# Which rows of product 0 take their row sums from loads of A by rows: 2, 4 and 6 in place of 3, 5 and 7

**Profiler page.** How to read it: one execution, slowest core, us unless ns; L and a number is a source line. 1 busy time by engine, 2 the same in 40 slices (tenths; PEclk the granted TensorE clock), 3 DMA queues, 4 the chain that set the end, 5 groups by cost and what they waited for, 6 DMA issues and landing times.

```text
span 1746.8 us, 19571 instructions
## 1 busy us (share of the span) xinstructions
PE 1730.8 (99%) x7788; PEld 1407.9 (81%) x7788; DVE 1198.8 (69%) x1229; ACT 1011.6 (58%) x1277; POOL 0.2 (0%) x4
## 2 busy tenths in 40 slices
PE   9999999999999999999999999999999999999998
PEld 5477888888888888888888887888788888888886
DVE  6988787966565546654565547554697658899995
ACT  1466765444466557765665447544565545667774
POOL 0000000000000000000000000000000000000000
PEclk9999999999999999999999999999999999999999
DMA  9998987455655557364656557555766657999994
GB/s 379 420 383 333 376 319 277 157 193 207 241 227 193 217 198 305 120 240 172 241 193 221 189 208 273 185 201 180 271 225 221 253 203 301 370 355 356 383 383 160
DMA packets 68107, 450.99 MB, mean 258 GB/s; under 512 B 7216, under 2 KB 11440, under 8 KB 14128
## 3 DMA queue, kind: packets, MB, share of 16 engines
q1 hardware_dynamic: 63792, 447.64, 67.9%
q10 hardware_dynamic: 4224, 2.10, 0.4%
HBM read 447.61 MB, written 2.10 MB: 257 GB/s over the span
## 4 chain that ended last, share of the span: by engine, by line
PE 95%; DVE 2%; ACT 1%; DMA 1%; issue 0%; SPq 0%; DVEq 0%; ACTq 0%
PE ps_main L1080 18%; PE ps_main L1082 18%; PE ps_main L1081 18%; PE ps_part L1082 9%; PE ps_part L1081 9%; PE ps_part L1080 9%; PE ps_main L1086 5%; PE ps_rows L1096 4%; DVE pool L1070 1%; DMA land<-in_at 1%; PE ps_h L1090 1%; PE ps_h L1091 1%; PE ps_h L1092 1%; ACT pool L748 1%; PE ps_h L1080 0%; PE ps_h L1082 0%
## 5 line engine op out<-in xcount | busy, mean ns | idle before, releaser
L1070 DVE TENSOR_TENSOR pool<-land,pool 128x2048 fp32r<-128x2048 f32 x374 | 853.2, 2288 | 403.9 <-ACT pool L748 285.3
L748 ACT CAST pool<-land 128x2048 fp32r<-128x2048 f32 x310 | 591.5, 1911 | 368.7 <-PE ps_part L1082 186.5
L1080 PE MATMUL ps_main<-pool,x_hi 128*128 128x512 f32 x1464 | 578.1, 395 | 4.2 <-DVE x_lo L1011 2.9
L1081 PE MATMUL ps_main<-pool,x_hi 128*128 128x512 f32 x1464 | 570.1, 389 | 0.0
L1082 PE MATMUL ps_main<-pool,x_lo 128*128 128x512 f32 x1464 | 570.0, 389 | 0.0
L1080 PEld LDWEIGHTS ps_main<-pool,x_hi 128*128 128x128 f32 x1464 | 275.1, 188 | 63.2 <-issue 5.1
L1082 PEld LDWEIGHTS ps_main<-pool,x_lo 128*128 128x128 f32 x1464 | 274.8, 188 | 57.5
L1081 PEld LDWEIGHTS ps_main<-pool,x_hi 128*128 128x128 f32 x1464 | 275.1, 188 | 56.5 <-issue 1.7
L1080 PE MATMUL ps_part<-pool,x_hi 128*128 128x512 f32 x712 | 280.2, 394 | 0.0
L1081 PE MATMUL ps_part<-pool,x_hi 128*128 128x512 f32 x712 | 277.2, 389 | 0.0
L1082 PE MATMUL ps_part<-pool,x_lo 128*128 128x512 f32 x712 | 277.1, 389 | 0.0
(11 more groups left out here) (115 smaller groups left out, 895.2 us busy)
## 6 DMA issues: line engine op xcount, KB each, us to landing
land<-in_at SPq DMA_DIRECT2D x333, 1024.0 KB, 4.9
land<-in_a SPq DMA_DIRECT2D x64, 1024.0 KB, 5.6
land<-in_a_rows SPq DMA_DIRECT2D x24, 1024.0 KB, 8.5
x_res<-in_x SPq DMA_DIRECT2D x8, 256.0 KB, 11.0
out<-h ACTq DMA_DIRECT2D x8, 256.0 KB, 5.4
land<-in_at SPq DMA_DIRECT2D x4, 256.0 KB, 4.6
agg<-in_xt SPq DMA_DIRECT2D x4, 256.0 KB, 13.7
h<-in_xt SPq DMA_DIRECT2D x4, 256.0 KB, 7.6
```

Source lines behind the costliest of these rows:

```text
L748: nc.scalar.copy(pool[:, HI[v], :], loaded(v)).then_inc(act_groups, 1)
L1070: nc.vector.tensor_tensor(pool[:, RAW[v], :], loaded(v), pool[:, HI[v], :].bitcast(F32), ALU.subtract).then_inc(lo_done, 1)
L1080: nc.tensor.matmul(bank[:, :], tile(hi, jt), block_hi, start=t.first and j == 0, stop=False)
L1081: nc.tensor.matmul(bank[:, :], tile(hi, jt), block_lo, start=False, stop=False)
```

**Timings so far.**

| | before |
|---|---|
| median of 3 runs | 1748.11 us |
| the profiled execution, its span | 1748.69 us, 1746.8 us |
| TensorE busy | 1730.8 us (99%) |
| VectorE busy | 1198.8 us (69%) |
| ScalarE busy | 1011.6 us (58%) |
| DMA | 450.99 MB, mean 258 GB/s |
| granted clock of TensorE | 0.998 of full speed |
| split blocks on VectorE (L1070) | 374 of 2.288 us |
| split blocks on ScalarE (L748) | 310 of 1.911 us |
| row sums on ScalarE (L828) | 24 of 1.914 us |

**Task.**

```python
# layer 0 (product 0): A' = alpha*A, diagonal + (1 - alpha)
x = layernorm(x + relu(inv_deg(A') * (A' @ x) @ W.T + b))     # needs row sums of A
# layer 1 (product 1)
x = layernorm(x + x @ W_self + (adj @ x / clip(rowsum(adj), 1)) @ W_neigh)
# layer 2 (products 2 to 6): three rounds, each product followed by a three-layer MLP
v = mlp(adj @ u); u = mlp(adj @ v); ...
x = layernorm(x + v)
# layer 3 (products 7 and 8)
x = layernorm(x + (adj / rowsum) @ x @ W_in + (adj.T / colsum) @ x @ W_out)
```

**Modification.** Rows 2, 4 and 6 take their sums from the loads by rows; rows 3, 5 and 7 are added up on VectorE. Blocks (3,3), (5,5), (5,6) and (7,7) are split by `MORE`; (4,4), (6,6) and (6,7) are split because their rows are in `SUMMED`. Five rows are added up and 24 loads by rows are made, as before. In product 0, 20 blocks are native and 44 split, where 24 and 40 were.

```diff
-SUMMED = (3, 5, 7)
-MORE = ((4, 4), (6, 6), (6, 7))
+SUMMED = (2, 4, 6)
+MORE = ((3, 3), (5, 5), (5, 6), (7, 7))
```

**Outcome.** The edit hardly moved the run time (+0.26%).

The kernel after takes 1753.53 us (median of 10 runs, 1753.02 to 1754.37) where the kernel before took 1749.11 us (10 runs, 1747.94 to 1751.36) beside it: ratio 1.0026, interval 1.0017 to 1.0034. The forecast was 1745.6 us, and the change made the kernel slower by 4.4 us.

The account below looks back on a forecast made before the run. The prediction took TensorE to bound the kernel: 1748.1 us less 2.5 us saved on native blocks, with most added delay covered, gave 1745.6 us, with 8 times in 10 between 1743.5 and 1750.0.

Parts of the forecast that it names:

- TensorE bounds the kernel where the change acts, so the time goes as its work goes: From 180 to 280 us TensorE is busy 20.00 of 20 us in all windows but one, so time follows its work.
- The number of loads by rows stays as it was: Across the kernel, the counts of loads by rows, added rows and small products were taken as unchanged.
- Four native blocks fewer save 2.5 us of TensorE: Four native blocks of 3.43 us become split ones of about 2.80 us, saving TensorE 2.5 us, 0.14%.
- Second uses of blocks fill the gaps: Second uses of blocks keep TensorE busy while first uses wait for splits, covering most of the delay.
- The way to the other side: Near product 0's end, VectorE's 25.1 us exceed its 14.2 us free by 10.9, giving 1756.5 us; slower by over 0.2%: 0.16.
- four more remainders: Extra VectorE work for the newly split blocks, 4 x 2.287 = 9.1 us.
- seven moved adds: Seven VectorE adds of 2.283 us, 16.0 us in all, move from row 6 to row 7, the end of product 0.

Follow-up runs that it names:

- run 12: Not a label of a run: the words say that the new kernel had executed 12 matmuls of second uses up to 104.5 us.

**Why the prediction was wrong.**

The main cause: the four extra megabytes that now have to be loaded before row 2's own blocks. `SUMMED` decides not only how rows are summed but where the loads by rows stand in the one DMA queue, four of them in the row ahead of each summed row. With rows 2, 4 and 6 they start in row 1. There the loads are the limit: between 62 and 101 us DMA moved 421 GB/s at a share of 1.02, at which a load of 1 MB (1.05 million bytes) takes 2.5 us, four of them 10 us. Blocks landed a median of 14.5 us after their issue, 8.9 before, and TensorE, which had been busy for all of these 39 us, stood idle for 6.55 of them. Two runs show that this is the loss. The new kernel with those four loads alone cut to 4 KB took 1747.5 us in place of 1753.5; the old kernel with its loads by rows put one row earlier, and its rows and blocks left as they were, took 1754.05 us beside 1748.11.

The Trainium skill, HBM Reference, Specifications (TRN2), says that a core streaming alone gets about 425 GB/s, more than its share of the pair's bandwidth, bounded by its 16 DMA engines. The trace agrees, with 421 GB/s over these 39 us at a share of 1.02: nothing was left for earlier loads to use.

Point by point:

- *TensorE bounds the kernel where the change acts, so the time goes as its work goes.* This is the step that failed. It was drawn from the end of product 0, where it is right: from 180 to 280 us TensorE was busy 20.00 of 20 us in every window of both kernels but one of 19.52 before the change. It is wrong for rows 1 to 3. There DMA was already at a share of 1.01 to 1.02 before the change, in the windows from 20 to 80 us, with TensorE still busy: two engines full at once. Such a stretch has little room for loads that come earlier. Of the 10 us that four loads take, 5 to 6 were lost; the other 4 to 5 (an estimate, the difference of the two) are how far the loads had been ahead.
- *The number of loads by rows stays as it was.* True, 24 in each kernel, and the wrong thing to count. The sum priced what the change adds and what it takes away, and put what it moves in the queue at nothing; the move alone measured 5.9 us in the old kernel.
- *Four native blocks fewer save 2.5 us of TensorE.* Right in size: TensorE's busy time was 1730.8 us before and 1728.4 in the new kernel with the four loads cut, both with a full granted clock at the start. But the four are a balance: row 2 has six native blocks fewer and row 4 three, row 3 four more and row 5 one more. In row 2, TensorE waits 2.0 us for blocks to be split even with the four loads cut, and 1748.1 - 2.5 + 2.0 = 1747.6 us is what that kernel took, within 0.2 us. A saving on the engine that bounds is worth the whole only if its feeders keep up in that very row.
- *Second uses of blocks fill the gaps.* In rows 1 and 2 there is almost nothing to fill with: up to 104.5 us the new kernel had run 12 matmuls of second uses, one block's worth, since only one block left of the diagonal had been loaded by the end of row 1 and two more come in row 2.
- *The way to the other side*: four more remainders and seven moved adds make VectorE too full from 200 to 280 us, and the time is 1756.5 us. It came near the measured time by luck. VectorE was busy there for 65.00 us after the change and 65.80 before, and TensorE never waited. Rows 6 and 7 were all split before as after, so no extra remainder falls there.

The kernel's own model, `Plan`, which fixes the orders with 2.54 us for a load, had the slowdown in it. Stepped to its end by itself it gives 1740.75 us for the old rows and 1743.25 us for the new ones: slower by 2.5 us, where 4.4 were measured.

**What to carry to other kernels.**

When a change moves transfers in a queue, look at the stretch they move into, not only at the one they leave and not at their number: where DMA has a share of 1.0, an earlier megabyte delays those behind it. Here four of them raised the median time from issue to landing from 8.9 to 14.5 us. A bounding engine that is busy 100% beside a full DMA may have little slack; check how far ahead the loads are before counting work saved on it. When TensorE waits for a split, follow the chain one or two steps on: here VectorE was named and the load was late. And where the program holds a model of its own time, ask that model about the change first.

**What was not expected of the hardware.**

In some runs TensorE's clock falls just after the start. The first native block ends at about 10 us and the second lands at about 12.1; in between TensorE idles. In the trace of the kernel after, after 2.04 us idle, the granted clock was 0.50 (1.2 GHz) from 13 to 15 us, and the first 64 matmuls after it took 29.43 us; in the trace of the kernel before, after 1.26 us, it stayed at 1.00 (2.4 GHz) and they took 27.73. The length of the idle time does not decide it: at the start the clock also fell after 1.93 and 2.36 us in other traces, and stayed after 1.79, 2.44 and 2.51. It falls in the middle of a kernel too: in the new kernel with its loads by rows one row later, a native block after 1.91 us of idle time took 5.37 us, where one after 1.76 us in the kernel after took 3.67.

The windows of the kernel after at the start:

```profile
13.00:14.00 1.00, 1.00 (x2) 0.44 (x2) 1.00 (x1) 0.62 (x1) 0.00 (x0) 0.50 0.92 385
14.00:15.00 1.00, 1.00 (x2) 0.34 (x1) 1.00 (x2) 0.00 (x0) 0.00 (x0) 0.50 1.11 447
```

The 1.7 us at the start are probably not what made the kernel slower. In the kernel before, which hardly waits later in product 0, they would be lost, and its runs spread over 3 us. In the two kernels whose blocks land late they would be hidden behind the loads: the ten runs of the kernel after lie within 1.35 us and the six of the old kernel with early loads within 1.1 us, both traces with the low clock at the start. That this explains the spread was read from the runs and not tested by itself.
